# Skip bias of half of the row tiles added by a transfer of POOL's queue instead of TensorE

## What was changed

A buffer with the skip bias on all 128 partitions, twice, is filled at the start. TensorE keeps the bias matmul of the first pair of row tiles and drops that of the second. When VectorE has added the product of the second pair, POOL issues a transfer that adds the buffer to these rows in SBUF; SyncE stores the group once this has landed, and the store stands one step later in its list, behind the next load.

```diff
+        bs_all = sb("bs_all", [P, JT // 2, D])
...
             def store_y(n):
                 u = n % 2
+                sp.wait_ge(s_y[0], n + 1)
+                sp.wait_ge(s_y_bs[u], 16 * (n // 2 + 1))
...
                     load_x(n + AHEAD)
-                for pair in range(2):
-                    sp.wait_ge(s_y[pair], n + 1)
-                store_y(n)
+                if n >= 1:
+                    store_y(n - 1)
 
             for n in range(TILES):
                 step(n)
+            store_y(TILES - 1)
...
+            def add_skip_bias(n):
+                p, tiles = nodes(n == FULL)
+                pool.wait_ge(s_y[1], n + 1)
+                rows = x_in[n % XR][0:p, 2:tiles, :]
+                pool.dma_start(rows, bs_all[0:p, 0:tiles - 2, :], accum_op=ALU.add).then_inc(s_y_bs[n % 2], 16)
+
             def step(n):
+                if n == 1:
+                    pool.wait_ge(s_bs, 16 * (JT // 2))
+                if n >= 1:
+                    add_skip_bias(n - 1)
                 if n + AHEAD < TILES:
                     gather(n + AHEAD)
...
             for n in range(TILES):
                 step(n)
+            add_skip_bias(TILES - 1)
...
+            for j in range(JT // 2):
+                act.dma_start(bs_all[:, j, :], bs[:].partition_broadcast(P)).then_inc(s_bs, 16)
...
                     for c in range(KC):
-                        pe.matmul(at, hT_low[pair][:, k, c, 0:p], w_qs[0][:, c, D:2 * D],
-                                  start=False, stop=False)
-                    done = pe.matmul(at, ones2[:, 0:p], bias2[:, 2 * D:3 * D], start=False, stop=True)
+                        done = pe.matmul(at, hT_low[pair][:, k, c, 0:p], w_qs[0][:, c, D:2 * D],
+                                         start=False, stop=pair == 1 and c == KC - 1)
+                    if pair == 0:
+                        done = pe.matmul(at, ones2[:, 0:p], bias2[:, 2 * D:3 * D], start=False, stop=True)
                 done.then_inc(s_mm[pair], 1)
```

More of the change, by code:

```diff
@@ L316, in build @@
         s_y = sem2("y_pair_ready")
+        s_bs = sem("skip_bias_loaded")
+        s_y_bs = sem2("y_with_skip_bias")
         s_k = sem("k_ready")
```

## The program it belongs to

```python
def _L0_gnn_ref(x, edge_index, edge_attr, Wq, bq, Wk, bk, Wv, bv, We, Ws, bs):
    N, E, NIN, H, C = (50000, 12500, 256, 8, 32)
    q = (x @ Wq + bq).reshape(n, H, C)
    k = (x @ Wk + bk).reshape(n, H, C)
    v = (x @ Wv + bv).reshape(n, H, C)
    e = (edge_attr @ We).reshape(-1, H, C)
    ...
    alpha = ex / denom[dst]
    out = jax.ops.segment_sum(v_j * alpha[:, :, None], dst, num_segments=n)
    out = out.reshape(n, HC)
    out = out + x @ Ws + bs
    return out
h = jnp.maximum(_layernorm(x, axis=-1), 0.0)
x = x + _L0_gnn_ref(h, edge_index, edge_attr_256, ...)
```

## Baseline

| | |
|---|---|
| time, median of 3 | 888.47 us |
| the profiled execution | 886.92 us, its span 884.9 us |
| TensorE busy | 844.1 us (95%) |
| VectorE busy | 792.9 us (90%) |
| POOL busy | 600.7 us (68%) |
| ScalarE busy | 540.9 us (61%) |
| bias matmuls of the skip product (L1172) | 391, 109.6 us busy |
| hardware queue of SyncE | 109.74 MB, 38.8% of the DMA engines' time |
| software queue of POOL | 48.89 MB, 24.1% |

### Profiler output for the unedited kernel

One profiled execution on the slowest core, in us unless ns is written; L12 is line 12 of the kernel. 1 busy time (PEld: TensorE's weight loads), 2 busy tenths in 40 slices (PEclk: granted clock), 3 DMA queues, 4 the chain that ended last, 5 costly groups with the idle time before them and its releaser, 6 DMA issues.

```text
span 884.9 us, 17675 instructions
## 1 busy us (share of the span) xinstructions
PE 844.1 (95%) x6415; PEld 798.1 (90%) x6415; DVE 792.9 (90%) x1852; ACT 540.9 (61%) x1152; POOL 600.7 (68%) x508
## 2 busy tenths in 40 slices
PE   0899999999999999999999999999999999999993
PEld 0799999999999999999999999999999999999983
DVE  4688889999999899899999998999999989999982
ACT  1566766666666666666666666666666666666620
POOL 4655647777677677776777777767767777677455
PEclk9999999999999999999999999999999999999997
DMA  7345555566666666676666667676677666667554
GB/s 201 138 143 193 196 161 182 171 208 186 181 199 188 189 191 183 204 196 183 196 195 198 191 185 212 192 184 203 198 189 194 188 206 193 186 206 194 142 95 51
DMA packets 74323, 161.34 MB, mean 182 GB/s; under 512 B 14057, under 2 KB 39772, under 8 KB 74236
## 3 DMA queue, kind: packets, MB, share of 16 engines
q1 hardware_dynamic: 44186, 109.74, 38.8%
q0 software_dynamic: 28352, 48.89, 24.1%
q10 hardware_dynamic: 1698, 1.58, 0.6%
HBM read 98.29 MB, written 64.30 MB: 184 GB/s over the span
## 4 chain that ended last, share of the span: by engine, by line
PE 87%; DVE 4%; issue 2%; POOL 2%; DMA 1%; ACT 1%; ACTq 0%; DVEq 0%; SPq 0%; POOLq 0%
PE ps_y L1165 20%; PE ps_y L1170 10%; PE ps_kv L1180 9%; PE ps_hT L1153 9%; PE ps_y L1172 5%; PE ps_kv L1202 5%; PE ps_kv L1185 5%; PE ps_q L1180 5%; PE ps_sums L1211 5%; PE ps_hT_edge L1125 4%; PE ps_q L1185 3%; PE ps_kv L1205 2%; PE ps_e L1143 2%; PE ps_q L1190 1%; PE ps_kv L1194 1%
## 5 line engine op out<-in xcount | busy, mean ns | idle before, releaser
L520 POOL DMA_INDIRECT x_edge<-in_x,tile_rows x196 | 205.4, 1048 | 179.6 <-PE ps_e L1143 125.9
L647 ACT ACTIVATE normed<-x_in,shift,rstd 128x256 f32<-128x256 f32 x391 | 221.5, 591 | 0.0
L1165 PE MATMUL ps_y<-w_qs_high,hT_high 128*128 128x256 f32 (+1 forms) x782 | 218.5, 302 | 0.0
L1165 PE MATMUL ps_y<-w_qs_low,hT_high 128*128 128x256 f32 (+1 forms) x782 | 202.4, 281 | 0.0
L534 POOL DMA_INDIRECT out_rows<-final,tile_rows x98 | 160.3, 1636 | 34.3 <-issue 20.7
L868 DVE TENSOR_TENSOR hT_low<-ps_hT,hT_high 128x512 fp32r<-128x512 f32 x196 | 133.7, 682 | 31.8 <-ACT hT_high L667 30.8
L1170 PE MATMUL ps_y<-w_qs_high,hT_low 128*128 128x256 f32 (+1 forms) x782 | 155.6, 280 | 0.0
L512 POOL TENSOR_TENSOR rstd<-var_eps,minus_half 128x6 f32<-128x6 f32 x98 | 133.0, 1357 | 31.0 <-DVE var_eps L890 25.9
L1165 PEld LDWEIGHTS ps_y<-w_qs_high,hT_high 128*128 128x128 f32 (+1 forms) x782 | 147.8, 189 | 0.0
L1165 PEld LDWEIGHTS ps_y<-w_qs_low,hT_high 128*128 128x128 f32 (+1 forms) x782 | 147.7, 189 | 0.0
L905 DVE TENSOR_TENSOR x_in<-ps_y,x_in 128x512 f32<-128x512 f32 x196 | 133.1, 679 | 13.5 <-PE ps_y L1172 12.0
(11 more groups left out here) (160 smaller groups left out, 1786.1 us busy)
## 6 DMA issues: line engine op xcount, KB each, us to landing
x_in<-in_x SPq DMA_DIRECT2D x97, 512.0 KB, 6.1
out_rows<-x_in SPq DMA_DIRECT2D x97, 512.0 KB, 3.1
dst_row<-dst_table SPq DMA_DIRECT2D x98, 64.0 KB, 5.2
x_edge<-in_x,tile_rows POOLq DMA_INDIRECT x196
e_in<-in_edge_attr,tile_rows POOLq DMA_INDIRECT x98
out_rows<-final,tile_rows POOLq DMA_INDIRECT x98
final<-dst_table SPq DMA_DIRECT2D x7, 56.0 KB
x_in<-in_x SPq DMA_DIRECT2D x1, 336.0 KB, 5.8
```

Of the source, the lines that this page charges most:

```text
L520: pool.indirect_dma_start(out=to, out_offset=None, in_=table[:, :], in_offset=bass.IndirectOffsetOnAxis(ap=tile_rows[:, n, k:k + 1], axis= ...
L647: done = act.activation(normed[0:p, j, :], x_in[n % XR][0:p, j, :], ACT.Relu, scale=rstd[r][0:p, 2 + j:3 + j], bias=shift[r][0:p, 2 + j:3 ...
L1165: pe.matmul(at, hT[pair][:, k, c, 0:p], w_qs[part][:, c, D:2 * D], start=c == 0 and part == 0, stop=False)
```

## Measured

About level: a run takes 0.45% less time than it did.

The changed kernel takes 883.29 us (median of six, 881.59 to 885.45) beside 887.79 us for the kernel before on the same chip: ratio 0.9955, 95% interval 0.9936 to 0.9974. It is 4 us faster. The prediction was 904 us, with a range from 868 to 945, and it held a slower kernel to be the likeliest.

What follows compares the result with a forecast made beforehand. TensorE sets the pace and would save 21 us (867 us), but POOL becomes pacer: +0.25 us a step over 98 steps gives 912 us, +0.8 gives 965. Going somewhat below the first sum, it predicted 904 us, range 868 to 945.

Steps and rivals of the forecast that it cites:

- a slower kernel: Whole kernel: chance 0.58 of slower, beside 0.33 of faster and 0.09 of within 0.3%.
- TensorE's saving: In the loop, 195 bias matmuls taken off TensorE free 0.11 us each: 21 us, 867 us if nothing else binds.
- POOL's sum: POOL's step: 7.03 us, two gaps of about 0.3 us and the issue, 8.7 us (issue 1.06) or 9.3 (1.65).
- POOL becomes the pacer unless the issue costs under 0.6 us: POOL's step against TensorE's new step of about 8.2 us: POOL sets the pace unless the issue is under about 0.6.
- upper sum: POOL's step with the issue at 1.65 us, the adding scatter's cost: +0.8 us a step, 965 us.
- The second cost: Gathers issued about 1.5 us later, behind 256 KB of skip bias in one queue, make VectorE wait; no size given.
- The later stores: Stores one step later cost nothing in the loop, with five buffers in the ring; a few us at the end.

## Afterwards

### Why the prediction was wrong

**TensorE's saving was sized right.** The prediction took 0.11 us for each of 195 bias matmuls, 21 us. The second pair's products did get shorter by 0.23 us a step (1.74 to 1.50 us in the medians), 23 us over 98 steps. With the transfer narrowed to 32 KB and POOL's power, which normalisation needs, replaced by a cheap multiplication, the kernel took 865.2 us, 21.3 us under the kernel before.

**The step that failed is POOL's sum.** The prediction said: 7.03 us of old work, two gaps of 0.3 us and an issue of 1.06 to 1.65 us make 8.7 to 9.3 us a step, so POOL becomes the pacer and the kernel slower by 24 us or more. POOL did become the pacer: its share of the chain that ended last is 62%, and its gathers no longer wait for TensorE. But it goes round in 8.27 us, under the 8.42 us that a step took before on average, and so the kernel got a little faster. The transfer was given 1.66 to 2.25 us of POOL a step and took 8.27 - 7.03 = 1.24. Two things were mis-sized. The issue is recorded as 0.95 us where it stands apart, as in the kernel with the cheap multiplication, and not as 1.06 or more. And it has one gap of 0.3 us, behind it, not two; 0.95 + 0.3 = 1.25 is close to the 1.24 measured. Where it follows a scatter without a wait its record is longer, up to 1.55 us, but starts before the scatter's ends, by 0.55 us in the median of 60 steps, so there is no gap ahead of it and only about 1 us of it lies behind the scatter. The error of 0.4 us and more is larger than the 0.15 us between POOL's round and the old step, and so it turned the sign.

The prediction also said that POOL becomes the pacer unless the issue costs under 0.6 us. With two gaps counted as it counted them the issue was worth 1.24 - 0.6 = 0.64 us: enough to make POOL the pacer, and too little to make the kernel slower. Its upper sum, 965 us, should have been 967 (0.8 us x 98 on 888.5); nothing hangs on that.

**The second cost was named and is real.** The prediction said that gathers issued later, behind 256 KB of skip bias, would make VectorE wait. Its waits for gathers between 50 and 830 us went from 3.5 to 23.9 us; with the transfer narrowed to 32 KB they were 1.1 us. The delay goes on to TensorE, whose transposes wait for the low parts that VectorE makes, 10.8 us where it was 0.6. The prediction gave this cost no number. POOL's round of 8.27 us in every step would be 873 us (887.8 less 98 x 0.15), and the kernel took 883.3; narrowing the transfer took away 6 of the 10 us between. That the forecast of 904 us is no further off than 21 us is in part luck, as the transfer's time on POOL was put too high by some 0.4 us x 98 = 41 us and the late gathers at nothing.

**The later stores were held to be free.** In the changed kernel nothing shows them to cost: the 865.2 us were reached with them in place. But with the transfer left out altogether, and so with the store issued 0.46 us behind the load, the kernel took 879.5 us, and 872.2 us with the stores in their old place. So they were free only where something kept them apart from the load, which here is their wait for the transfer: the store came 3.6 us behind the load in the median.

**The main cause of the measured outcome.** TensorE's saving of 21 us is given back but for 4 by two costs of the transfer that act side by side: POOL's time (8.27 us a round, where a step takes 8.20 on average once both costs are gone) and the 256 KB, which make the gathers land late (DMA share 0.69 to 0.84). With POOL's power made 1.16 us shorter the kernel took 875.7 us; with the bytes cut to 32 KB 876.7 us; with both 865.2 us. By the ratios to the kernel before, taking either away brings only 6 or 7 us and taking away both brings 17 (0.9955 less 0.9768). Seen from the other side, POOL's time alone costs 11 us (0.9887 less 0.9768), the bytes alone 10 (0.9878 less 0.9768), and both together 17 and not the 20 of their sum. So they seem to overlap, each hiding a part of the other. This difference of 4 us is about as large as what the intervals of the four ratios (0.002 each way) leave open, and in which steps it would arise isn't shown. With TensorE's matmul left in beside the transfer the kernel took 893.8 us, 7 us over the kernel before, and the saving brought 11 of its 21 us on top of that.

Two things aren't separated. The cheaper multiplication frees POOL and also brings the normalisation's factors 1.16 us earlier. It wasn't tried in the kernel before, but there VectorE, which takes these factors, doesn't wait for them in any row between 50 and 830 us, and in the changed kernel it waits for them 4.2 us in total; this speaks for the first effect. And the narrow transfer cuts the bytes but also moves the store, to 5.0 us behind the load from 3.6 in the median; as the place of the store was worth 7 us in a kernel without the transfer, a part of what is put down to the bytes may be this.

**VectorE is not the cause, though it looks like it.** TensorE's new waits name it. Cutting 0.27 us a step from its work changed nothing in the kernel before (886.95 us), brought 5.5 us in the changed one, and 3 to 4 us in the one without transfer. It passes on the waits for gathers; that a lighter one makes up part of them is my reading.

### What to carry to other kernels

Work moved off the engine that sets the pace is worth its full time only while the engine that takes it keeps slack below the new, shorter step; so compare the new pacer's round with the step after the change and with the mean step before, to a tenth of a microsecond, as the sign hangs on that. When two costs act side by side, undoing one shows only a part (6 and 7 us here, of 17); undo both before calling either small. And a run that takes a transfer out also takes out its waits: look where the neighbouring loads and stores have gone before using it as a base.

### What the runs showed of the hardware

- An adding transfer of 128 x 2 KB from SBUF to SBUF is recorded on POOL as 0.95 us where POOL had waited (median, in the kernel with the cheap multiplication), and up to 1.55 us where it followed a scatter at once, with its start inside the scatter's record (the changed kernel, 1.24 us on average). There it lands 5.9 us after issue (median; 3.4 to 8.9). The Trainium skill, "Perfetto Trace Analysis", section "DMA Instruction — SWDGE (GPSIMD)", says that such an instruction's end in the profile is the end of descriptor generation and not of the data's movement; the 1.24 us beside 5.9 us agree.
- Its issue cost hardly goes by bytes here: with 256 B for each of 128 partitions instead of 2 KB the least recorded time was 894 ns against 897 ns.
- POOL's power on 128 x 6 elements takes 1.37 us and a multiplication of the same shape 0.21 us.
- Where SyncE's hardware queue puts its traffic changes when the gathers of POOL's software queue land: without any transfer of the bias, a store of 512 KB issued 0.46 us behind a load of 512 KB, instead of 0.92 us ahead of one, doubled VectorE's waits for gathers, 8.6 to 18.3 us. The Trainium skill, "DMA: Bandwidth & Descriptors", section "SWDGE vs HWDGE vs iDMA", says that the software and the hardware path feed different queues inside each engine and that the engine takes turns between them; these waits agree with it, but no run shows the turns themselves.
